# Attention and routed experts on one core: base and expert a round later, and the down matrix split after it is chosen

**Trace summary.** The page is one execution under the profiler, slowest core; times in us unless marked ns, Lnnn a source line. Parts: engine busy times, 40 slices in busy tenths (PEclk is TensorE's granted clock), DMA queues, the critical chain, the costliest instruction groups (busy, mean ns, idle before and its releaser), DMA issues.

```text
span 99.5 us, 2332 instructions
## 1 busy us (share of the span) xinstructions
PE 90.7 (91%) x723; PEld 81.2 (82%) x723; DVE 73.2 (74%) x224; ACT 64.2 (65%) x177; POOL 49.8 (50%) x87
## 2 busy tenths in 40 slices
PE   5976999999999989988999999999999999996850
PEld 1356898787998889977999999999999988875740
DVE  3529758789579995999299949876985798984170
ACT  3146624926496799797927994797659385465930
POOL 7500482398943986399586809853870017400000
PEclk9999999999999999999999999999999999999996
DMA  2899999999999500002700300030003002023006
GB/s 56 286 300 360 369 349 289 313 327 370 354 347 349 177 10 0 0 3 56 165 0 0 105 0 0 0 112 7 0 8 101 2 0 79 26 77 134 0 7 211
DMA packets 12859, 13.31 MB, mean 134 GB/s; under 512 B 1096, under 2 KB 12400, under 8 KB 12784
## 3 DMA queue, kind: packets, MB, share of 16 engines
q1 hardware_dynamic: 12560, 12.91, 40.8%
q10 hardware_dynamic: 288, 0.26, 0.8%
HBM read 10.53 MB, written 2.10 MB: 127 GB/s over the span
## 4 chain that ended last, share of the span: by engine, by line
PE 67%; DVE 8%; POOL 6%; issue 5%; DMA 5%; ACT 4%; SPq 1%; ACTq 1%; DVEq 0%; POOLq 0%
PE ps_y L721 14%; PE ps_v L721 14%; PE ps_s L721 10%; PE ps_t L721 9%; PE ps_o L721 8%; PE ps_h L721 7%; DMA wv_sb<-in_wv 5%; PE ps_z L806 4%; POOL z L282 2%; POOL nm L273 2%; DVE stats L501 2%; PE ps_s L780 2%; DVE x_sb L579 1%; ACT sq L420 1%; SPq L198 1%
## 5 line engine op out<-in xcount | busy, mean ns | idle before, releaser
L240 POOL TENSOR_TENSOR xs<-xT_sb,xs 128x512 fp32r<-128x512 f32 x7 | 9.1, 1294 | 12.5 <-ACT xs L334 12.5
L721 PE MATMUL ps_v<-wvs,cs 128*128 128x256 f32 x96 | 13.2, 286 | 1.5 <-DVE wvs L497 1.4
L721 PEld LDWEIGHTS ps_v<-wvs,cs 128*128 128x128 f32 x96 | 11.9, 188 | 2.3 <-issue 2.1
L721 PE MATMUL ps_t<-xs,mc 128*128 128x256 f32 x96 | 13.1, 285 | 0.0
L721 PE MATMUL ps_s<-cs,ts 128*128 128x128 f32 (+1 forms) x96 | 12.9, 280 | 0.0
L579 DVE SCALAR_TENSOR_TENSOR x_sb<-ps_o,rinv,x_sb 128x256 f32<-128x256 f32 x15 | 6.6, 479 | 7.8 <-PE ps_o L721 7.7
L501 DVE BATCH_NORM_STATS2 stats<-x_sb 128x6 f32<-128x256 f32 x32 | 12.0, 416 | 0.4
L721 PEld LDWEIGHTS ps_t<-xs,mc 128*128 128x128 f32 x96 | 12.1, 189 | 0.2
L721 PEld LDWEIGHTS ps_s<-cs,ts 128*128 128x128 f32 x96 | 12.2, 191 | 0.0
L721 PE MATMUL ps_y<-wbs,zs 128*128 128x256 f32 x78 | 11.2, 290 | 0.0
L363 ACT ACTIVATE prob<-ps_s,nmax,rs 128x128 f32<-128x128 f32 x8 | 3.7, 457 | 11.7 <-DVE nmax L529 11.7
(11 more groups left out here) (129 smaller groups left out, 212.5 us busy)
## 6 DMA issues: line engine op xcount, KB each, us to landing
cT_sb<-in_ctxT SPq DMA_DIRECT2D x8, 256.0 KB, 6.7
xT_sb<-in_xT SPq DMA_DIRECT2D x8, 256.0 KB, 6.5
x_sb<-in_x SPq DMA_DIRECT2D x8, 256.0 KB, 6.7
cw_sb<-in_conv_wT SPq DMA_DIRECT2D x4, 512.0 KB, 6.1
out<-x_sb SPq DMA_DIRECT2D x7, 256.0 KB, 2.2
up_sb<-in_up_aug SPq DMA_DIRECT2D x2, 260.0 KB, 3.8
dw_sb<-in_down_w SPq DMA_DIRECT2D x1, 512.0 KB, 7.3
ua<-ua SPq DMA_DIRECT2D x1, 512.0 KB, 4.2
```

What stands on the lines that cost most here:

```text
L240: g.tensor_tensor(lo, src, raw(hi), ALU.subtract).then_inc(done, 1)
L721: return t.matmul(dst, lhsT, rhs, start=start, stop=stop, skip_group_check=True)
```

**Old kernel.**

- median of 3 runs: 100.8 us (100.66 to 101.0)
- profiled execution, own time: 101.32 us
- its span: 99.5 us
- TensorE busy: 90.7 us, 91% of the span
- VectorE, ScalarE, GpSimd busy: 73.2, 64.2, 49.8 us
- TensorE busy from 50 to 80 us: 30.00 of 30.00 us
- TensorE busy from 90 to 99.5 us: 5.26 of 9.50 us
- granted TensorE clock, mean: 0.991

**Computes.**

```python
def _L0_ffn_ref(x, base_W, base_b, disc_mu, disc_sigma, down_W, down_b, up_W, up_b, conv_W, conv_b):
    base = jnp.einsum('btd,od->bto', x, base_W) + base_b
    m1 = x.mean(axis=1)
    m2 = (x * x).mean(axis=1)
    inv_var = 1.0 / (disc_sigma * disc_sigma)
    losses = (m2 . inv_var - 2.0 * m1 . (disc_mu * inv_var) + sum(disc_mu**2 * inv_var)) / D
    idx = jnp.argmin(losses, axis=0)
    ...
    h = jax.nn.relu(jnp.einsum('btd,bdr->btr', x, Wd) + bd[:, None, :])
    a = jnp.einsum('btr,brd->btd', h, Wu) + bu[:, None, :]
    y = jnp.einsum('btd,bod->bto', a, Wc) + bc[:, None, :]
    return base + y
x = x + _L0_xattn_ref(_layernorm(x, axis=-1), ctx_1024, ctx_1024, w_q, w_k, w_v, 1)
x = x + _L0_ffn_ref(_layernorm(x, axis=-1), ...)
```

**Change tried.** The base and the expert of an item run one round later, and z and the ReLU results get three buffers (DEEP). The down matrices are no longer split ahead of use: ScalarE writes the high part of the chosen one, and GpSimd (the last two items: VectorE) subtracts it for the low part. The product of negated mean and scale is gone; z is (x - mean) * scale. The down product moves behind the next projection, and the order of the last stretch is new.

```diff
+    DEEP = 3
-        dws = sb("dws", [P, E, 2, KD, R], f32r)
-        zs = sb("zs", [P, 2, 2, KD, S], f32r)
+        zs = sb("zs", [P, DEEP, 2, KD, S], f32r)
+        ha = sb("ha", [P, DEEP, S], f32r)
...
+        y_ps[B - 1] = [ps_y[B % 2][:, 0:D], ps_o[:, 0:D]]
...
+        def down_twice(e):
+            return dw_sb[:, bass.ds(e, 1), :, :].rearrange("p e k (a r) -> p (e k) a r", a=1).broadcast_to((P, KD, 2, R))
...
-                    g.tensor_tensor(nm2[:, b, :], negm[:, :], rs2[:, b, :], ALU.mult).then_inc(q["nm2_ok"], 1)
-                    g.tensor_scalar(z[:, t, :], x2[:, b, t, :], rs2[:, b, t:t + 1], nm2[:, b, t:t + 1],
-                                    ALU.mult, ALU.add).then_inc(q["z_ok"], 1)
+                    g.tensor_scalar(z[:, t, :], x2[:, b, t, :], negm[:, t:t + 1], rs2[:, b, t:t + 1],
+                                    ALU.add, ALU.mult).then_inc(q["z_ok"], 1)
+            def select_down_lo(b):
+                pool.wait_ge(q["pick_ok"], b + 1)
+                e = pool.value_load(pick[0:1, b, 0:1], min_val=0, max_val=E - 1)
+                pool.wait_ge(q["dsel_hi"], b + 1)
+                g.tensor_tensor(dsel[:, b % 2, LO, :, :, :], down_twice(e), raw(dsel[:, b % 2, HI, :, :, :]),
+                                ALU.subtract).then_inc(q["dsel_lo"], 1)
# GpSimd, in round i
                     normalize(i - 1)
+                if i >= 2:
+                    select_down_lo(i - 2)
# ScalarE
-                a.activation(dst, src.broadcast_to((P, 2 * KD, 2, R)), ACT.Copy).then_inc(q["dsel_ok"], 1)
+                copy_hi(dsel[:, b % 2, HI, :, :, :], down_twice(e), q["dsel_hi"])
-                    copy_hi(dws[:, :, HI, :, :], dw_sb[:, :, :, :], q["dw_hi"])
-                if i >= 2:
-                    relu(i - 2, e)
                 if i >= 1:
                     z_squares(i - 1)
+                if i >= 2:
+                    relu(i - 2, e)
# VectorE, rounds and last stretch
-                if i >= 4:
-                    finish(i - 4)
+                if i >= 5:
+                    finish(i - 5)
-                        sub_lo(dws[:, :, LO, :, :], dw_sb[:, :, :, :], dws[:, :, HI, :, :], q["dw_lo"])
             moments2(L - 1)
             v_lo(L)
+            finish(L - 5)
             pt_lo(L)
-            finish(L - 4)
             residual(L)
             moments2(L)
+            z_lo(L - 1)
+            finish(L - 4)
+            normalize_last()
             h_lo(L - 2)
-            z_lo(L - 1)
-            normalize_last()
             finish(L - 3)
-            finish(L - 2)
             z_lo(L)
             argmin(L - 1)
+            select_down_lo(L - 1)
             argmin(L)
+            select_down_lo(L)
             h_lo(L - 1)
             h_lo(L)
+            finish(L - 2)
             finish(L - 1)
             finish_last()
# TensorE, in round i
                     transpose_z(i - 1)
-                if i >= 2:
-                    down(i - 2)
...
                     project_v(i + 1)
+                if i >= 2:
+                    down(i - 2)
...
-                if i >= 2:
-                    base(i - 2)
                 if i >= 3:
-                    expert(i - 3, chosen(i - 3))
+                    base(i - 3)
+                if i >= 4:
+                    expert(i - 4, chosen(i - 4))
# TensorE, last stretch
             transpose_p(L)
+            expert(L - 4, chosen(L - 4))
+            base(L - 3, (0,))
+            attend(L)
+            base(L - 3, (1,))
             down(L - 2)
-            attend(L)
-            base(L - 2, (0,))
             transpose_z(L - 1)
-            base(L - 2, (1,))
             expert(L - 3, chosen(L - 3))
-            expert(L - 2, chosen(L - 2))
-            base(L - 1, (0,))
+            base(L - 2)
             transpose_z(L)
             losses(L - 1)
+            base(L - 1, (0,))
+            losses(L)
             base(L - 1, (1,))
-            losses(L)
+            down(L - 1)
             base(L, (0,))
-            down(L - 1)
             down(L)
             base(L, (1,))
+            expert(L - 2, chosen(L - 2))
             expert(L - 1, chosen(L - 1))
             expert(L, chosen(L))
```

More of the change, by code:

```diff
@@ L116, in xattn_ffn_program @@
         negm = sb("negm", [P, QT])
-        nm2 = sb("nm2", [P, B, QT])
         rs2 = sb("rs2", [P, B, QT])
         z = sb("z", [P, QT, D])
-        zs = sb("zs", [P, 2, 2, KD, S], f32r)
+        zs = sb("zs", [P, DEEP, 2, KD, S], f32r)
         sq = sb("sq", [P, S])
@@ L126, in xattn_ffn_program @@
         dsel = sb("dsel", [P, 2, 2, KD, 2, R], f32r)
-        h_f = sb("h_f", [P, 2, S])
-        ha = sb("ha", [P, 2, S], f32r)
-        hb = sb("hb", [P, 2, S], f32r)
+        h_f = sb("h_f", [P, DEEP, S])
+        ha = sb("ha", [P, DEEP, S], f32r)
+        hb = sb("hb", [P, DEEP, S], f32r)
         ps_t, ps_v, ps_s, ps_o, ps_z, ps_h = [pb(n) for n in ("ps_t", "ps_v", "ps_s", "ps_o", "ps_z", "ps_h")]
@@ L142, in xattn_ffn_program @@
         y_ps[B - 2] = [ps_v[:, t * D:(t + 1) * D] for t in range(QT)]
-        y_ps[B - 1][QT - 1] = ps_o[:, 0:D]
+        y_ps[B - 1] = [ps_y[B % 2][:, 0:D], ps_o[:, 0:D]]
         fold_bank = [ps_h, ps_y[1], ps_y[0], ps_y[1]]
@@ L158, in xattn_ffn_program @@
         names = ("warm_ok id0 id_ok idh0 idh_ok mask0 mask_ok pow_ok ones_ok hone_ok bd_ok bias0 bias8_ok bias_ok "
-                 "wq_summed wqc_ok mc_ready mc_hi mc_lo wv_hi wv_lo wb_hi wb_lo dw_hi dw_lo "
+                 "wq_summed wqc_ok mc_ready mc_hi mc_lo wv_hi wv_lo wb_hi wb_lo "
                  "sg2_ok iv_ok muiv_ok tab_ok lossc_ready lossc_ok u_ready u_sum u_hi u_lo u_row u_twice "
@@ L163, in xattn_ffn_program @@
                  "s_ready max_ok nmax_ok exp_ok pt_ready pt_hi pt_lo o_ready rinv_ok x2_ok st2_ok mom2_ok "
-                 "var2_ok negm_ok rs2_ok nm2_ok z_ok z_ready z_hi z_sq z_lo l_ready nloss_ok best_ok pick_ok dsel_ok "
+                 "var2_ok negm_ok rs2_ok z_ok z_ready z_hi z_sq z_lo l_ready nloss_ok best_ok pick_ok dsel_hi dsel_lo dsel_lo_last "
                  "h_ready h_hi relu_ok hb_ok h_lo y_ready fin_ok").split()
@@ L263, in rstd2 @@
                     pool.wait_ge(q["rs2_ok"], b)
-                    pool.wait_ge(q["nm2_ok"], b)
+                    pool.wait_ge(q["z_ok"], QT * b)
                 g.tensor_scalar(var2[:, :], mom2[:, b, :, 1], 1.0, EPS, ALU.mult, ALU.add).then_inc(q["var2_ok"], 1)
@@ L269, in rstd2 @@
                 g.tensor_tensor(rs2[:, b, :], var2[:, :], half_neg[:, :], ALU.pow).then_inc(q["rs2_ok"], 1)
-                if b < B - 1:
-                    pool.wait_ge(q["rs2_ok"], b + 1)
-                    pool.wait_ge(q["negm_ok"], b + 1)
-                    g.tensor_tensor(nm2[:, b, :], negm[:, :], rs2[:, b, :], ALU.mult).then_inc(q["nm2_ok"], 1)
             def normalize(b):
-                pool.wait_ge(q["nm2_ok"], b + 1)
+                pool.wait_ge(q["negm_ok"], b + 1)
+                pool.wait_ge(q["rs2_ok"], b + 1)
                 pool.wait_ge(q["x2_ok"], QT * (b + 1))
@@ L324, in _ @@
             L = B - 1
+            select_down_lo(L - 2)
             rstd2(L - 1)
@@ L381, in select_down @@
                 if b == 0:
-                    act.wait_ge(q["dw_lo"], 1)
+                    act.wait_ge(down_in, 16)
                     act.wait_ge(q["bd_ok"], 32)
@@ L385, in select_down @@
                     act.wait_ge(q["h_ready"], b - 1)
-                src = raw(dws[:, bass.ds(e, 1), :, :, :]).rearrange("p e h k (a r) -> p (e h k) a r", a=1)
-                dst = dsel[:, b % 2, :, :, :, :].rearrange("p h k a r -> p (h k) a r")
-                a.activation(dst, src.broadcast_to((P, 2 * KD, 2, R)), ACT.Copy).then_inc(q["dsel_ok"], 1)
+                copy_hi(dsel[:, b % 2, HI, :, :, :], down_twice(e), q["dsel_hi"])
             def relu(b, e):
                 act.wait_ge(q["h_ready"], b + 1)
-                if b >= 2:
-                    act.wait_ge(q["h_lo"], b - 1)
-                    act.wait_ge(q["y_ready"], b - 1)
+                if b >= DEEP:
+                    act.wait_ge(q["h_lo"], b - DEEP + 1)
+                    act.wait_ge(q["y_ready"], b - DEEP + 1)
                 bias = bd_sb[:, bass.ds(e, 1)]
-                a.activation(ha[:, b % 2, :], h_ps[b], ACT.Relu, bias=bias).then_inc(q["h_hi"], 1)
-                a.activation(h_f[R:2 * R, b % 2, :], h_ps[b][R:2 * R, :], ACT.Relu,
+                a.activation(ha[:, b % DEEP, :], h_ps[b], ACT.Relu, bias=bias).then_inc(q["h_hi"], 1)
+                a.activation(h_f[R:2 * R, b % DEEP, :], h_ps[b][R:2 * R, :], ACT.Relu,
                              bias=bd_sb[R:2 * R, bass.ds(e, 1)]).then_inc(q["relu_ok"], 1)
-                a.activation(hb[0:R, b % 2, :], h_ps[b][0:R, :], ACT.Relu,
+                a.activation(hb[0:R, b % DEEP, :], h_ps[b][0:R, :], ACT.Relu,
                              bias=bd_sb[0:R, bass.ds(e, 1)]).then_inc(q["hb_ok"], 1)
             def z_hi(b):
-                if b >= 2:
```

(51 more changed lines are left out.)

**Effect.** The edit cost 8.3% of the run time.

The changed kernel takes 109.51 us (median of 4 runs, 109.01 to 109.99) against 100.82 us: a ratio of 1.0834, 95% interval 1.0771 to 1.0897, so it is 8.7 us slower. The prediction was 101.6 us. The profiled execution took 109.78 us, its span is 108.0 us.

The account below looks back on a forecast made before the run. TensorE was taken to pace the rounds, VectorE and ScalarE the last stretch; -0.5 + 0.9 + 0.4 - 0.2 + 0.2 = +0.8 us gave 101.6 us, range 100.2 to 102.7.

Parts of the forecast that it names:

- The last z gains 0.3 to 0.5 us: Last stretch: last z 0.3 to 0.5 us earlier, being 2.4 us less 0.7 (down product) and 1.4 (two finishes).
- 0.3 us of idle time saved over the early rounds: Early rounds: z comes some 1.2 us earlier without the tiny product, but TensorE's wait mostly stays; 0.3 us saved.
- The chain behind the last losses: +0.9, +0.4, -0.2 and +0.2 us: Kernel's end: late last argmin 0.9, second subtraction 0.4, shorter copies give some back, two finishes and close stores 0.2 us.
- the terms of the split: Behind the last losses: argmin waiting for a down subtraction +0.9, second subtraction +0.4, shorter copies -0.2 us.
- The last term: Kernel's end: two 0.69 us finishes instead of one before the last additions, three stores ending close together; +0.2 us.
- One finish ahead of the last attention: Last stretch, VectorE: one 0.68 us finish is put ahead of the last attention and adds to the chain.
- Moved work fills idle time: Strongest opposite case: early waits vanish, moved base and expert fill TensorE's last-stretch idle time, ScalarE less loaded; near 99.7 us.

**Why the prediction was wrong.**

It said 101.6 us, slower by 0.8 us; the kernel took 109.5 us, slower by 8.7 us. The direction was right, and the sum missed most of the loss.

The main cause of the measured outcome is the new order of the last stretch together with the split of the down matrix after it is chosen: with that split undone (all matrices split ahead of use again) and two lines of the last stretch put back (the down product of item 5 ahead of the last attention, the finish of item 3 ahead of the z subtraction of item 6) the kernel took 1.0221 of the time before, against 1.0834 with the change, which is some 6.2 of the 8.4 us by these ratios and the 100.8 us of before. With the split undone alone it took 1.0459, so about 3.8 us go with the split (1.1 us of that is TensorE's clock in the profiled executions) and 2.4 us more with the two lines. The remaining 2.2 us were not traced to one part of the change.

- *The last z gains 0.3 to 0.5 us* (2.4 us from the rounds, less 0.7 us of a down product and 1.4 us of two finishes, VectorE's final additions). This step failed most: the transposes of the last z came 6.3 us later (94.19 against 87.92 us). Of the 6.6 us between, 3.9 us arose in the rounds (next point) and 2.6 us in the last stretch, where 2.1 us more were forecast and 4.7 us measured. There the prediction counted work that was put ahead of the last normalization on TensorE and VectorE, but not the order on ScalarE. On ScalarE the copies of z of item 6 stand behind the ReLUs of item 5, which wait for the down product that now comes after the attention; and the base of item 5 waits for the accumulator bank of item 3, whose finish stands behind that z. From the last attention to the transposes of the last z it took 9.10 us in place of 5.37. With the finish alone moved ahead it took 6.88 us, with ScalarE's copies ahead as well 6.42, and with down product and finish back and the split undone 5.23.
- *0.3 us of idle time saved over the early rounds*, and with 2.1 us of moved work the scores of the last item 2.4 us earlier. Wrong: TensorE's idle time over the rounds rose by 2.5 us (from 1.1 to 3.6 us), and those scores came 1.5 us later (78.48 against 76.94 us). z came earlier relative to its round, as said: in round 3 it ended 3.45 us after the losses ahead of it, not 4.46 us. But the down product, moved behind the projection, had covered GpSimd's 1.28 us subtraction of the context, and a new subtraction of 0.74 to 0.90 us was put ahead of it. The projection waited 0.96 and 1.44 us. With the context's subtraction first again these 2.4 us fell to 0.7 and the rounds from 48.83 to 47.05 us; with the split undone 1.3 us of them stayed.
- *The chain behind the last losses: +0.9, +0.4, -0.2 and +0.2 us.* Nearly right: 1.3 us forecast, 1.9 us measured (10.96 against 9.02). The argmin came 0.88 us later relative to the losses (1.27 against 0.39), as forecast, and the terms of the split held: 1.1 us forecast, and with the split undone the stretch took 9.83 us, 1.1 us less. The last term was too small: two finishes instead of one ahead of the last additions, and three stores close together, were put at 0.2 us, and without the split 0.8 us were left (9.83 against 9.02). Removing the argmin's lateness by a changed order on VectorE brought nothing there (11.01 us), since the other subtraction then came late.
- *One finish ahead of the last attention*, 0.7 us of the 1.4 us above. The way was right: 4.99 us against 3.99 from the last losses of the rounds to the attention, of which 0.5 us is more work for TensorE (busy 4.26 us against 3.75). No run isolated the finish; the trace has VectorE's low part of the probabilities starting 0.6 us later behind that finish (84.08 - 80.10 against 81.95 - 78.56), and half a base, which stands ahead of the attention, waiting 0.50 us for it.
- *TensorE's clock.* Not in the sum at all. TensorE idled 2.87 us ahead of the base of item 5, the granted clock stood at 0.50 for the 5.6 us behind that, and the base took 2.90 us where it took 1.62 us at full clock: some 1.3 us. That is not the main part: of the four executions of the changed kernel the one at a mean clock of 1.000 still took 109.01 us, and with that wait removed (the finish moved ahead of the z subtraction) the slow clock came a few us later.
- *Moved work fills idle time*, the way to the other side (99.7 us), did not happen: the orders of the engines, not TensorE's work, set the stretch. But base and expert one round later are not the whole loss: with them kept, and the split and the two lines put back as above, 2.2% remained, and what they cost in it was not tried alone.

**What to carry to other kernels.**

When an instruction is moved in one engine's order, follow its result through every other engine's order before summing: here a 0.7 us product moved behind an attention held up ScalarE, through it VectorE, and through a bank to be freed TensorE itself. Look also at what the moved work used to cover, since a wait that the profile does not show may be hidden by exactly that work. In a stretch where TensorE idles, leave room in the range for its clock.

**What the runs showed of the hardware.**

In the changed kernel TensorE's granted clock fell within an idle time of 2.87 us (0.50 from 90.5 us, which is 1.2 GHz of 2.4) and came back about 7 us later, while TensorE was busy (1.00 from 97.5 us). With the wait for the finish removed it fell only after an idle time of 1.76 us had ended (1.00 over 90 to 92 us, 0.56 over 92 to 95 us). The Trainium skill, "TensorE: Matmul & The Clock Gate", section "What's actually happening", says that the throttled state is the default and activity releases it; the changed kernel's trace agrees, in that the fall began in the idle time, with 0.82 over 88.7 to 91.4 us.

VectorE and GpSimd got in each other's way on operations that read SBUF twice. After the change, in round 2:

```profile
37.59 1.30 POOL L243 TENSOR_TENSOR xs<-xT_sb,xs 128x512 fp32r<-128x512 f32 x1
37.61 1.83 DVE L503 TENSOR_TENSOR ub<-u_f,ua 65x512 fp32r<-65x512 f32 x1
...
43.88 0.71 DVE L503 TENSOR_TENSOR ub<-u_f,ua 65x512 fp32r<-65x512 f32 x1
```

The subtraction that began 0.02 us after GpSimd's took 1.83 us, about GpSimd's 1.30 us and its own time; its shortest was 0.65 us. Before the change the product of two tiny tiles on GpSimd took 1.21 us in round 3, from 42.53 us, while VectorE did two such subtractions:

```profile
42.41 1.26 DVE L497 TENSOR_TENSOR ub<-u_f,ua 65x512 fp32r<-65x512 f32 x2
```

In the later rounds that product took 0.19 us. So most of the time that its removal was to save had been spent beside VectorE's subtractions, not on the product. The change also puts one of the two subtractions earlier in VectorE's order, which no run tried alone. That z took 1.52 us in that round after the change, with another such subtraction inside its time, fits this, but was not tried alone. The Trainium skill, "SBUF — State Buffer", section "SBUF: two separate sides", says that a port pair is locked for a whole instruction by whichever of the two starts first, a VectorE operation with two inputs in SBUF or a GpSimd one that reads SBUF; the 1.83 us agree.
